# A quantised MLP whose two quantile searches, weight rounding and quantising are rearranged, with idle TensorE products in the first search

## The edit

The rounding of the weights is moved into the last quarter of the second cross attention's heads (a class `Ternary`, in the tile `R`), with GpSimd adding over partitions in place of TensorE. Both searches lose the round between the halves; what it counted is kept by two small VectorE operations in each round of the upper half. The split of columns between VectorE and ScalarE becomes 1536 to 512 in the first search, in two pieces of flags, and 5376 to 2816 in the second, in four. In the first search TensorE does six products of 256 columns into an unused bank behind each count; nothing reads them. The scan takes one operation for the maximum and the minimum. Upper halves are taken piece by piece in the stage before a search, quantising before the first product goes by quarters, and the last step of quantising before the second product is on ScalarE. The Gelu table is loaded at the end of the first search.

```diff
+class Ternary:
+
+
+    def __init__(self, weights, R):
+        self.W = weights.W
+        flat = R[:, :, :].rearrange("p b c -> p (b c)")
+        self.scaled = flat[:, 0:2 * QH]
+        self.wb = flat[:, 2 * QH:3 * QH].bitcast(BF16).rearrange("p (w n) -> p w n", w=2)
+        self.part, self.gam, self.rgam = (flat[:, 3 * QH + 2 * i:3 * QH + 2 * i + 2] for i in range(3))
+
+    def sums(self, dve):
+        for w in range(2):
+            last = dve.tensor_reduce(self.part[:, w:w + 1], self.W[:, w * QH:(w + 1) * QH], AX.X, ALU.add, apply_absolute_value=True)
+        return last
+
+    def mean(self, dve, chain):
+        chain.link(dve.tensor_scalar(self.gam, self.gam, 1.0 / (QH * C), 1e-5, ALU.mult, ALU.add))
+        return dve.reciprocal(self.rgam, self.gam)
+
+    def rounded(self, dve, chain, w):
+        t = self.scaled[:, w * QH:(w + 1) * QH]
+        chain.link(dve.tensor_scalar(t, self.W[:, w * QH:(w + 1) * QH], self.rgam[:, w:w + 1], MAGIC, ALU.mult, ALU.add))
+        chain.link(dve.tensor_scalar(t, t, MAGIC + 1.0, MAGIC - 1.0, ALU.min, ALU.max))
+        return dve.tensor_scalar(self.wb[:, w, :], t, -MAGIC, None, ALU.add)
...
+                            if not before and h == 4:
+                                pool.wait_ge(q["sums_ready"], 1)
+                                pool.partition_all_reduce(d["ternary"].gam, d["ternary"].part, P, bass.bass_isa.ReduceOp.add).then_inc(q["sums_added"], 1)
...
+                    def weights_rounded(h):
+
+                        if h == 3:
+                            d["ternary"].sums(dve).then_inc(q["sums_ready"], 1)
+                        if h == 8:
+                            dve.wait_ge(q["sums_added"], 1)
+                            ch.link(d["ternary"].mean(dve, ch))
+                        if h in (9, 11):
+                            ch.link(d["ternary"].rounded(dve, ch, (h - 9) // 2))
+
                     def others(h):
+                        if kind == "cross1" and not before:
+                            weights_rounded(h)
...
-def abs_quantile(nc, k, s, tag, a, n, buf, small, ones, ps):
+def abs_quantile(nc, k, s, tag, a, n, buf, small, ones, ps, parts, table=None, spare=None):
...
-    NM = n * 5 // 8
+    NM = sum(parts)
     W = 256
-    PIECE = min(NM, 2560)
-    pieces = NM // PIECE
+    starts = [sum(parts[:i]) for i in range(len(parts))]
     HALF = float(P * (n - NM) // 2)
-    rounds = 15 + 1 + 16
+    rounds = 15 + 16
...
         @block.tensor
         def _(pe):
             for i in range(rounds):
-                for c in range(NM // W):
-                    if c * W % PIECE == 0:
-                        pe.wait_ge(q["masked"], pieces * i + c * W // PIECE + 1)
-                    pe.matmul(ranks, ones["bit"][:, :], flags[:, c * W:(c + 1) * W], start=(c == 0), stop=False)
+                for j, (at, width) in enumerate(zip(starts, parts)):
+                    pe.wait_ge(q["masked"], len(parts) * i + j + 1)
+                    for c in range(at, at + width, W):
+                        pe.matmul(ranks, ones["bit"][:, :], flags[:, c:c + W], start=(c == 0), stop=False)
                 pe.wait_ge(q["signs_counted"], i + 1)
                 pe.matmul(ranks[:, 0:1], ones["half"][:, :], small["signs"][:, :], start=False, stop=True).then_inc(q["summed"], 1)
+                if spare is not None:
+                    for c in range(6):
+                        pe.matmul(ps[:, 6, 0:W], ones["bit"][:, :], spare[:, c % 2, 0:W], start=True, stop=True)
...
+            if table is not None:
+                act.activation(small["warm"][:, :], small["warm"][:, :], table)
...
             def total_of(values, scale):
 
-                for c in range(pieces):
-                    at = slice(c * PIECE, (c + 1) * PIECE)
+                for at, width in zip(starts, parts):
+                    at = slice(at, at + width)
                     dve.tensor_scalar(flags[:, at], values[:, at], scale, cand[:, 0:1], ALU.mult, ALU.is_lt).then_inc(q["masked"], 1)
                 done[0] += 1
 
@@ -1941,26 +1986,32 @@
                 dve.wait_ge(q["summed"], done[0])
                 ch.link(dve.tensor_reduce(total, ranks, AX.X, ALU.add))
 
-            def descend(values, bits, limit):
+            def remember(limit):
+
+                ch.link(dve.tensor_scalar(small["mask"][:, :], total, limit, None, ALU.is_gt))
+                ch.link(dve.copy_predicated(upto[:, :], small["mask"][:, :], total))
+
+            def descend(values, bits, limit, remembering):
 
                 cd.link(dve.memset(cand[:, :], 1.0 - 2.0 ** -bits))
                 for r, (_, scale) in enumerate(rounds_of(values, bits)):
                     total_of(values, scale)
                     ch.link(dve.tensor_scalar(pre[:, :], cand[:, :], 2.0 if r else 1.0, -0.5 if r < bits - 1 else -1.0, ALU.mult, ALU.add))
+                    if remembering and r:
+                        remember(limit)
                     summed()
                     link = cd.link if r < bits - 1 else ch.link
                     link(dve.scalar_tensor_tensor(cand[:, :], total, limit, pre[:, :], ALU.is_le, ALU.add))
-
-            ch.link(dve.tensor_scalar(hi, halves[:, :, 1], 0x7FFF, None, ALU.bitwise_and))
-            descend(hi, 15, float(low) - HALF)
-            cd.link(dve.tensor_scalar(cand[:, :], cand[:, :], 1.0, None, ALU.add))
-            total_of(hi, 1.0)
-            ch.link(dve.tensor_scalar(pre[:, :], cand[:, :], -0.5, None, ALU.add))
+                if remembering:
+                    remember(limit)
+
+            ch.link(dve.memset(upto[:, :], P * n - HALF))
+            descend(hi, 15, float(low) - HALF, True)
+            ch.link(dve.tensor_scalar(pre[:, :], cand[:, :], 0.5, None, ALU.add))
             ch.link(dve.tensor_copy(small["word"][:, 1:2], pre[:, :]))
             ch.link(dve.scalar_tensor_tensor(lo, hi, pre[:, 0:1], halves[:, :, 0], ALU.is_equal, ALU.mult))
-            summed()
-            ch.link(dve.tensor_scalar(rank[:, :], total, -1.0, float(low + P * n) - 2 * HALF, ALU.mult, ALU.add))
-            descend(lo, 16, rank[:, 0:1])
+            ch.link(dve.tensor_scalar(rank[:, :], upto[:, :], -1.0, float(low + P * n) - 2 * HALF, ALU.mult, ALU.add))
+            descend(lo, 16, rank[:, 0:1], False)
             ch.link(dve.tensor_scalar(cand[:, :], cand[:, :], 0.5, None, ALU.add))
             ch.link(dve.tensor_copy(small["word"][:, 0:1], cand[:, :]))
...
                 dve.tensor_scalar(m, t, v, BIG, ALU.is_le, ALU.mult).then_inc(q["above_ready"], 1)
                 dve.wait_ge(q["above_ready"], c + 1)
-                ch.link(dve.tensor_tensor(t, t, m, ALU.max))
-                dve.tensor_reduce(lower[:, c:c + 1], t, AX.X, ALU.min).then_inc(q["magnitude_used"], 1)
+                dve.tensor_tensor_reduce(t, t, m, 1.0, BIG, ALU.add, ALU.min, lower[:, c:c + 1]).then_inc(q["magnitude_used"], 1)
...
-            @block.tensor
-            def _(pe):
-                pe.wait_ge(q["absum_ready"], 3)
-                pe.matmul(ps[:, 0, 0:2], onesf[:, :], gam[:, :], start=True, stop=True).then_inc(q["absum_done"], 1)
-
-            @block.vector
-            def _(dve):
-                ch = Chain(dve, q["dve_step"])
...
-                dve.wait_ge(q["absum_done"], 1)
-                ch.link(dve.tensor_scalar(gam[:, :], ps[:, 0, 0:2], 1.0 / (QH * C), 1e-5, ALU.mult, ALU.add))
-                ch.link(dve.reciprocal(rgam[:, :], gam[:, :]))
-                for w in range(2):
...
-        s.barrier()
-
-
-        with nc.Block(no_gpsimd_drain=True) as block:
...
+                def upper(n):
+                    dve.wait_ge(q["hT_ready"], n + 1)
+                    dve.tensor_scalar(buf["hi"][:, n * QT:(n + 1) * QT], magnitude_halves(hT[:, n, :]), 0x7FFF, None, ALU.bitwise_and).then_inc(q["hi_ready"], 1)
+
                 for n in range(NQ):
                     ln_stats(dve, ch, [X[:, n * QB + b, :] for b in range(QB)], stats[:, n * QB:(n + 1) * QB], mv[:, n * QB:(n + 1) * QB], q["mv_ready"])
                     if n >= 1:
                         apply(n - 1)
+                    if n >= 3:
+                        upper(n - 3)
                 apply(NQ - 1)
+                for n in range(NQ - 3, NQ):
+                    upper(n)
...
+                pool.memset(onesf[:, :], 1.0).then_inc(q["ones_ready"], 1)
+                pool.memset(halfs[:, :], 0.5).then_inc(q["ones_ready"], 1)
+                pool.memset(bits[:, :], 1.0).then_inc(q["ones_ready"], 1)
+                pool.memset(less[:, :], -MAGIC).then_inc(q["ones_ready"], 1)
+                pool.memset(small["warm"][:, :], 0.0).then_inc(q["ones_ready"], 1)
...
-        abs_quantile(nc, k, s, "q1", hflat, N1, buf, small, dict(one=onesf, half=halfs, bit=bits), ps)
+        ones = dict(one=onesf, half=halfs, bit=bits)
+        abs_quantile(nc, k, s, "q1", hT[:, :, :].rearrange("p q t -> p (q t)"), N1, buf, small, ones, ps, (768, 768), ACT.Gelu, wb)
...
```

(100 more changed lines are left out.)

## The program it belongs to

```python
def _quant_act_int8(x):
    amax = jnp.maximum(jnp.quantile(jnp.abs(x), 1.0 - 0.005), 1e-05)
    s = 127 / amax
    return jnp.clip(jnp.round(x * s), -128, 127) / s

def _quant_w_ternary(w):
    gamma = jnp.mean(jnp.abs(w)) + 1e-05
    return jnp.clip(jnp.round(w / gamma), -1.0, 1.0) * gamma

def _L1_ffn_ref(x, ln_g, ln_b, w1, w2):
    h = _layernorm(x, ln_g, ln_b)
    h = _qlinear(h, w1)            # quantise both operands, then the product: 128 -> 512
    h = jax.nn.gelu(h, approximate=False)
    return _qlinear(h, w2)         # 512 -> 128

x = _layernorm(x + _L1_ffn_ref(x, ...))
```

## Baseline

| stage of the last block (timeline of the trace) | from, us | to, us |
|---|---|---|
| last layer norm of the cross attention ends | | 2305.99 |
| weights rounded (2307.33 the first reduction) | 2306.97 | 2312.48 |
| layer norm, transposes; the fourth copy of the transpose ends | 2313.58 | 2325.42 |
| magnitudes' upper halves for the first search | 2326.27 | 2327.50 |
| first search, 32 rounds | 2327.56 | 2420.74 |
| scan and scale behind it | 2421.16 | 2429.95 |
| quantising, first product, Gelu | 2431.09 | 2446.50 |
| upper halves for the second search | 2447.42 | 2451.85 |
| second search, 32 rounds | 2451.91 | 2597.82 |
| scan and scale behind it | 2598.47 | 2624.79 |
| quantising, second product, residual, layer norm | 2626.01 | 2656.98 |
| whole span; the profiled execution took 2661.7 us | 0 | 2659.9 |

### Profiler output for the unedited kernel

The page is one execution under the profiler, slowest core; times in us unless marked ns, Lnnn a source line. Parts: engine busy times, 40 slices in busy tenths (PEclk is TensorE's granted clock), DMA queues, the critical chain, the costliest instruction groups (busy, mean ns, idle before and its releaser), DMA issues. The chain is left out here.

```text
span 2659.9 us, 32490 instructions
## 1 busy us (share of the span) xinstructions
PE 2036.7 (77%) x10241; PEld 1306.7 (49%) x10254; DVE 1940.1 (73%) x3534; ACT 1384.2 (52%) x2434; POOL 1268.6 (48%) x1171
## 2 busy tenths in 40 slices
PE   4888887888888873876899988698798999553551
PEld 1333333333333323773666666587676676432451
DVE  3899999999999996557988784566554464644658
ACT  4777776777777741223555553243353453234662
POOL 3899999999999993007655550100011111100001
PEclk7999999999999997787999998798799999755995
DMA  3444444444444431001000000100000000000000
GB/s 117 145 143 145 143 159 143 143 160 144 143 146 153 143 111 40 24 1 43 1 1 1 14 1 1 50 1 0 9 9 1 9 8 1 1 0 0 1 0 16
DMA packets 44247, 157.90 MB, mean 59 GB/s; under 512 B 3520, under 2 KB 5312, under 8 KB 43840
## 3 DMA queue, kind: packets, MB, share of 16 engines
q1 hardware_dynamic: 44096, 156.07, 17.4%
HBM read 153.96 MB, written 2.10 MB: 59 GB/s over the span
## 5 line engine op out<-in xcount | busy, mean ns | idle before, releaser
L581 POOL TENSOR_TENSOR m_hc<-m_h,m_rows 128x512 f32<-128x512 f32 x512 | 650.9, 1293 | 37.9 <-DVE m_h L524 26.0
L635 PE MATMUL m_ps<-m_hc,ident 128*128 128x512 f32 x1024 | 542.0, 638 | 85.2 <-POOL m_hc L581 68.4
L524 DVE TENSOR_TENSOR_SCAN m_h<-m_dA,m_ps 128x512 f32<-128x512 f32 x336 | 398.0, 1201 | 38.8 <-PE m_ps L651 34.7
L635 PEld LDWEIGHTS m_ps<-m_hc,ident 128*128 128x128 f32 x1024 | 182.5, 200 | 338.4 <-POOL m_hc L581 215.1
L601 ACT ACTIVATE m_dA<-m_dt,m_A 128x508 f32<-128x508 f32 x336 | 236.0, 714 | 72.9 <-DVE m_h L524 71.0
L571 POOL TENSOR_TENSOR m_dBu<-m_dtu,m_rows 128x512 f32<-128x512 f32 x176 | 230.9, 1312 | 2.8 <-POOLq L79 2.8
L524 DVE TENSOR_TENSOR_SCAN m_h<-m_ps,m_dBu 128x512 f32<-128x512 f32 x176 | 213.4, 1212 | 0.5 <-POOL m_dBu L571 0.4
L1902 PE MATMUL q_ps<-q_junk,q_bits 128*128 128x256 bf16 x800 | 120.2, 310 | 118.9 <-DVE q_junk L1937 118.9
L512 DVE TENSOR_TENSOR m_ps<-m_ps,m_rows 128x512 f32<-128x512 f32 x256 | 178.4, 697 | 16.4 <-PEq L79 3.9
L1177 POOL TENSOR_TENSOR cross_nullpart<-cross_prob,cross_nv 128x260 f32<-128x260 f32 x64 | 40.3, 629 | 307.5 <-DVE cross_osb L835 176.9
L844 DVE TENSOR_REDUCE cross_mx<-cross_ps 128x4 f32<-128x512 f32 x96 | 65.9, 687 | 127.6 <-PE cross_ps L764 127.4
(11 more groups left out here) (344 smaller groups left out, 4759.7 us busy)
## 6 DMA issues: line engine op xcount, KB each, us to landing
m_rows<-m_rows_dram SPq DMA_DIRECT2D x128, 1024.0 KB, 5.3
cross_ctq<-in_ctx SPq DMA_DIRECT2D x8, 512.0 KB, 4.2
w_W<-in_c_w SPq DMA_DIRECT2D x1, 3072.0 KB, 9.6
m_taps<-in_mamba_taps SPq DMA_DIRECT2D x4, 512.0 KB, 7.7
m_Wp<-in_mamba_w SPq DMA_DIRECT2D x4, 443.0 KB, 6.5
f_Wq<-in_f_w SPq DMA_DIRECT2D x2, 768.0 KB, 8.0
f_Wr<-in_f_w SPq DMA_DIRECT2D x2, 580.0 KB, 6.0
X<-in_x SPq DMA_DIRECT2D x1, 1024.0 KB, 4.7
```

The source lines that it names most:

```text
L524: dve.tensor_tensor_scan(h[:, g % H_SLOTS, :], decay_of(g), term_of(g), 0.0, ALU.mult, ALU.add).then_inc(q["scan_done"], 1)
L581: pool.tensor_tensor(hc[:, g % 6, :], h[:, g % H_SLOTS, :], row_of(g, 1), ALU.mult).then_inc(q["hc_done"], 1)
L635: pe.matmul(ps[:, g % MC, :], ident[:, :], hc[:, g % 6, :], start=(i < MC), stop=(i >= NK - MC)).then_inc(q["acc_done"], 1)
```

## A guess before measuring

One chain bounds the last block: VectorE's flags, TensorE's products, VectorE's reduction and next candidate. Gains of 19, 11, 8, 6, 6, 1 (first search's upper halves) and 2 make 53 us, so 2610 us, range 2598 to 2624.

## Timing with the edit

The edit saved 2.2% of the run time.

The changed kernel took 2604.24 us (median of four runs, 2602.24 to 2606.22) against 2663.45 us, a ratio of 0.978 with an interval of 0.9768 to 0.9792. Beside a later experiment, on another chip, it took 2607.57 us against 2666.11 us, a ratio of 0.9779 (0.9765 to 0.9792). So 59 us are gained, where 53 were forecast.

The account below looks back on a forecast made before the run.

Parts of the forecast that it names:

- The first search: First search of the last block: idle products raise the clock, a round takes 2.25 us, 74 us instead of 93, 19 gained.
- The break between the halves: Between the halves of the first search: 3 us, counted within its 74 us.
- The alternative that was priced: First search: clock stays at 0.50, a round takes about 2.95 us, the search gains nothing, total 2630 us.
- the slower ending that was named: Idle products hold up counts at 0.50, combined scan and rounding cost far more: 2672 us; chance of slower 0.03.
- The scans: Scans behind the searches: one pass of 2.29 us less in each of five chunks, in all 11 us gained.
- the pieces: Upper halves and quantising by pieces hide behind Gelu, with its table load: 8 us gained.
- the second search: Second search of the last block: one round fewer and a shorter first piece, 6 us gained.
- the end: End of the kernel: four passes of 1.23 us moved to ScalarE and little waiting, 6 us gained.
- the rounding of the weights: Weights' rounding moved into cross attention's heads: saves 6.6 us, adds about 4.4 us to VectorE there, so 2 gained.

## Afterwards

### Why the prediction was right, and where its steps were off

**The main cause.** The kernel became 59 us faster by two things. About 20 us are TensorE's idle products (the products that nobody reads), through the clock: without them the changed kernel takes 2627.5 us, 39 us less than the kernel before on that chip, and its first search runs at a granted clock of 0.50 throughout, with 2.92 us a round; with them it runs at 1.00 with 2.18. The other 39 us are the rest of the change together, as that run shows. What each part of them gave had no run of its own, the weights' stage apart, and is read from the stages of one trace before and one after: 11.7 us in the two scans, 7.6 in quantising and Gelu, 6.9 in the second search, 6.6 in the last stage, 6.7 in the weights' stage that is gone and 0.7 in the layer norm's, less 2.2 us that the first search loses at the low clock: 38.

**The first search.** The forecast was that the idle products raise the clock within a few rounds, that it stays, that a round then takes 2.25 us, and that this gains 19 us. The clock rose in the second round, a round takes 2.18 us in the upper half and 2.25 in the lower, and the search went from 93.2 to 74.9 us: 18.2. (TensorE is busy 12.74 of 20 us there, 64%, where the forecast had 70.) The break between the halves, put at 3 us, took 3.9 us more than a round, with a slow round of 2.79 us behind it. The reason for the gain is shown from both sides. The kernel before with nothing but the idle products added gained 15.3 us, at a clock of 1.00; and the changed kernel with idle products in the first three rounds only was back at a clock of 0.50 by the seventh, and took 2625.7 us. The Trainium skill, page "TensorE: Matmul & The Clock Gate", section "A second HAM failure mode: psum-queue depth-cycling", tells of a kernel in which short pauses between groups of products make the clock go down and up. The trace agrees as to the way down: with idle products in three rounds only, TensorE's pauses were 1.24 us each while the clock was still up, and it did not stay up; it did not rise again in the rounds that followed. The alternative that was priced, a clock that stays at 0.50, a round of 2.95 us and a total of 2630 us, is what the changed kernel without idle products measures: 2.92 us in the upper half, 2.98 in the lower, and 2627.5. Nothing of the slower ending that was named, 2672 us, was seen: the counts are not held up, the combined pass of the scan takes as long as one of the two, and the rounding costs the heads at most 1.0 us.

**No count is delayed.** The prediction has the idle products lie in VectorE's time at full clock. They take 0.81 us behind the count, and the next flags come 0.56 us after they end. At 0.50 they take 1.44 us and end just as the next flags come, so the two slow rounds at the start took 2.92 and 2.82 us, no more than the 2.92 of rounds without them at that clock.

**The scans, the pieces, the second search, the end.** The forecasts were 11, 8, 6 and 6 us, from durations of passes in the trace before; measured 11.7, 7.6, 6.9 and 6.6. In the scans VectorE goes from one pass to the next without a gap, so that a pass of 2.29 us taken out is 2.29 us gained; the combined pass takes no longer than one of the two that it replaces (2293 ns, and 83 ns for its read). In the second search the left-out round gave less than a round. From the last count of the upper half to the first of the lower half are 15.27 us in place of 17.34, so 2.1 us gained for a round of 4.2: in the kernel before, VectorE's 8.75 us operation that takes the lower halves ran while TensorE counted the extra round, and now it runs alone. Most of the rest is in rounds that are 0.16 us shorter (4.02 and 4.08 us in place of 4.18 and 4.24). In the first search the same stretch fell from 7.02 us to 6.09, and to 6.44 without the idle products; so at the low clock the left-out round gave 0.6 us, less than the rounds lost by becoming some 0.08 us longer.

**The step that failed** is the rounding of the weights. The prediction let it save 6.6 us as a stage but charged 4.4 us for VectorE's work in the cross attention's heads, "where it has no gaps", so 2. That came from heads at 2275 to 2282 us, the last ones; the rounding went to the first quarter of them, at 1948 to 1984 us, where VectorE waits up to 3.40 us for TensorE. There it costs 0.3 to 1.0 us: the heads from the first to the twelfth take 46.77 or 46.78 us in four traces without the rounding and 47.04 to 47.79 in four with it. So the term is about 6 us. With the rounding put back into a stage of its own, with TensorE's sum, the kernel spent 6.4 us on the stage and took about 5 us more (a ratio to the kernel before of 0.9798 in place of 0.9779), on intervals too wide to part 2 from 6 alone; the heads' times in the traces do part them. The term was 4 us too small, out of the 6 that the forecast of 53 us lacked.

**What the sum couldn't hold.** The changed kernel's profiled run lost 1.9 us before the last block. Its product behind the last heads took 10.14 us where that of the kernel before took 7.38, by the same code behind the same pause. That is not the change's: the changed kernel without idle products took 7.38 us there and with three rounds of them 8.77, and the kernel before with idle products added, whose cross attention is untouched, took 9.01.

### What to carry to other kernels

Where a chain through several engines leaves TensorE idle in each short round, look at the granted clock of that stretch: products that nobody reads gave 20.5 us in this search, where the rearranging without them lost 2.2. They cost nothing here because they ended by the time that the next ones were due, and in the first three rounds alone they were not enough. A round that is left out gives back only the part of its time in which no other work was done: 2.1 us and not 4.2 in the second search. Work moved into an earlier phase is priced by the waits of the very stretch that it goes to, not by another stretch of the same loop. A sum over partitions on GpSimd, close to its ordinary operations, wants many microseconds of idle time on either side, or another engine.

### What the runs showed of the hardware that was not expected

GpSimd's sum over partitions costs far more than its 0.41 us where it follows and precedes ordinary operations closely: among the heads it starts 5.62 us after GpSimd's last operation, its input long there, and GpSimd's next operation 6.75 us after it, with nothing shown that it waited for; in a stage of its own it starts 4.2 us after its input, and the next tensor operation 6.6 us after its own, while memsets in between ran at once. The changed kernel with the weights rounded in such a stage was 16.5 us slower, and with TensorE's sum there about 5. Where GpSimd had been idle for long, in the scan, the same operation started 0.14 us after its input (VectorE's step was ready at 2401.60 us):

```profile
2401.74 0.38 POOL L2047 PARTITION_ALL_REDUCE q_most<-q_step  x1 [84.21 <-DVE q_step L2029]
```

So the cost can hide in idle time. The Trainium skill, page "GPSIMD Engine Reference", section "2.1 Instruction dispatch", says that the first call of freshly loaded code costs about 6 us and has no instruction of its own in the profile. The 5.62 us before the sum agree with that; what the wait on the way back is, no run here shows.

TensorE's clock fell in some executions and not in others at the same place of the same code, behind the output product's 1.50 us pause. The kernel before and the changed kernel, TensorE's timeline:

```profile
2287.88 7.38 PE L1022 MATMUL cross_ps<-w_W,cross_oT 128*128 128x128 f32 x64 [1.50 <-PEq L79]
```

```profile
2287.09 10.14 PE L1048 MATMUL cross_ps<-w_W,cross_oT 128*128 128x128 f32 x64 [1.50 <-PEq L79]
```

The 64 products took 7.38 and 10.14 us, and the granted clock between 2288 and 2292 us was 1.00 and 0.50. The changed kernel's second trace has 10.15, and the untouched cross attention of the kernel before, in the run with idle products added, 9.01. A few microseconds between two traces can be of this kind, and a difference of that size is not read from one profile each.
